# Windowed cross attention: query and key projections as three fp32r products, the norm moved to VectorE, two reloads swapped

## The edit

The key product (from tile 2 on) and the query product (from tile 1 on) become three fp32r products each: weights and rows are split into a rounded part and the rest (hi·hi, hi·lo, lo·hi). ACT makes the rounded parts (`cond_high`, `rows_high`), POOL the rests (`cond_low`, `rows_low`). The norm moves from ACT to DVE and no longer needs `shift`, so POOL has two small operations less. SP waits for POOL's `cond_low` before it reloads `cin`, and issues `cin_v` in front of `xin`. Several semaphores are merged, with the same waits.

```diff
@@ scalar, end of the attention stage @@
-            else:
-                window.apply_norm(1)
...
             if d == DUOS - 2:
-                window.apply_norm(0)
                 window.scale_biases()
+        window.weights_high()
+        window.rows_high(1)
@@ vector, end of the attention stage @@
+            if d == DUOS - 2:
+                window.apply_norm(0)
...
+        window.apply_norm(1)
         y_out(DUOS - 1, 1)
@@ window_phase, sync @@
         def load_key(m):
-            work.wait_full(sp, "K", m - 1)
+            if isinstance(m, int) and m <= 2:
+                work.wait_full(sp, "K", m - 1)
+            else:
+                wait(sp, clo_ready, m - 2)
             sp.dma_start(cin[:], c_t[m]).then_inc(c_loaded, 16)
...
+            if real(i + 1):
+                load_value(i + 1)
             if real(i + 3):
                 load_x(i + 3)
-            if real(i + 1):
-                load_value(i + 1)
@@ gpsimd @@
             pool.tensor_tensor(rstd[:], veps[:], pow_half[:], ALU.pow).then_inc(rstd_done, 1)
-            wait(pool, rstd_done, 3 * m + 1)
-            pool.tensor_tensor(shift[:], mv[:, 0:1], rstd[:], ALU.mult).then_inc(rstd_done, 1)
-            wait(pool, rstd_done, 3 * m + 2)
-            pool.tensor_tensor(shift[:], shift[:], minus[:], ALU.mult).then_inc(rstd_done, 1)
+
+        def weights_low():
+            pool.wait_ge(biases_ready, 3)
+            pool.tensor_tensor(w_hl[1][:], w_sb[:], w_hl[0][:].bitcast(F32), ALU.subtract).then_inc(w_lo, 1)
+
+        def cond_low(m):
+            wait(pool, chi_ready, m - 1)
+            pool.tensor_tensor(c_hl[1][:], cin[:], c_hl[0][:].bitcast(F32), ALU.subtract).then_inc(clo_ready, 1)
+
+        def rows_low(m):
+            wait(pool, xhi_ready, m)
+            pool.tensor_tensor(x_hl[1][:], xln[:], x_hl[0][:].bitcast(F32), ALU.subtract).then_inc(xlo_ready, 1)
...
         def slot(i):
+            if isinstance(i, int) and i == 0:
+                weights_low()
+            elif real(i + 1):
+                cond_low(i + 1)
+            if real(i + 1):
+                rows_low(i + 1)
             if real(i + 2):
                 add_norm(i + 2)
@@ scalar @@
-        def apply_norm(m):
-            wait(act, rstd_done, 3 * m + 3)
-            if not (isinstance(m, int) and m == 0):
-                work.wait_full(act, "Q", m - 1)
-            act.activation(xln[:], xin[:], ACT.Identity, bias=shift[:, 0:1], scale=rstd[:, 0:1])\
-               .then_inc(xln_ready, 1)
+        def rows_high(m):
+            wait(act, xln_ready, m + 1)
+            work.wait_full(act, "Q", m - 1)
+            act.activation(x_hl[0][:], xln[:], ACT.Copy).then_inc(xhi_ready, 1)
+
+        def cond_high(m):
+            wait(act, c_loaded, 16 * m + 16)
+            work.wait_full(act, "K", m - 1)
+            act.activation(c_hl[0][:], cin[:], ACT.Copy).then_inc(chi_ready, 1)
+
+        def weights_high():
+            act.activation(w_hl[0][:], w_sb[:], ACT.Copy).then_inc(biases_ready, 1)
...
             v_out(i, 1)
             if real(i + 2):
-                apply_norm(i + 2)
+                cond_high(i + 2)
+                rows_high(i + 2)
@@ vector @@
+        def apply_norm(m):
+            wait(dve, rstd_done, m + 1)
+            if isinstance(m, int) and m == 1:
+                work.wait_full(dve, "Q", 0)
+            elif not isinstance(m, int) or m > 1:
+                wait(dve, xlo_ready, m - 1)
+            dve.tensor_scalar(xln[:], xin[:], mv[:, 0:1], rstd[:, 0:1], ALU.subtract, ALU.mult).then_inc(xln_ready, 1)
...
             softmax_of(i, 1)
+            if real(i + 2):
+                apply_norm(i + 2)
             if real(i - 1):
                 y_out(i - 1)
@@ tensor @@
         def query(m):
-            wait(pe, xln_ready, m + 1)
             work.wait_free(pe, "Q", m)
-            pe.matmul(work.tile("Q")[:], w_two["q"], xln[:], start=True, stop=True).then_inc(work.full_sem("Q"), 1)
+            if isinstance(m, int) and m == 0:
+                pe.wait_ge(xln_ready, 1)
+                ins = pe.matmul(work.tile("Q")[:], w_two["q"], xln[:], start=True, stop=True)
+            else:
+                if isinstance(m, int):
+                    pe.wait_ge(w_lo, 1)
+                wait(pe, xlo_ready, m)
+                ins = split3(pe, work.tile("Q")[:], split_weights(0), lambda b, k: x_hl[b][:], 1)
...
+            else:
+                wait(pe, clo_ready, m - 1)
+                ins = split3(pe, work.tile("K")[:], split_weights(1), lambda b, k: c_hl[b][:], 1)
+            ins.then_inc(work.full_sem("K"), 1)
```

More of the change, by code:

```diff
@@ L127 @@
 WindowPool = namedtuple("WindowPool", "constants add_norm spread_keys rest")
-WindowAct = namedtuple("WindowAct", "scale_biases apply_norm k_out q_out rest")
-WindowVector = namedtuple("WindowVector", "groups layernorm clear_pads softmax_of rest")
+WindowAct = namedtuple("WindowAct", "scale_biases weights_high rows_high k_out q_out rest")
+WindowVector = namedtuple("WindowVector", "groups layernorm apply_norm clear_pads softmax_of rest")
 WindowTensor = namedtuple("WindowTensor", "key query query_read scores values rest")
@@ L713, in window_phase @@
     bv_diag, bq_scaled, bo_all = sb("bv_diag", [P, P]), sb("bq_scaled", [P, 1]), sb("bo_all", [P, 1])
-    pow_half, eps, minus = (sb(n, [P, 1]) for n in ("pow_half", "eps", "minus"))
+    pow_half, eps = sb("pow_half", [P, 1]), sb("eps", [P, 1])
     carrier = sb("carrier", [P, 1])
@@ L718, in window_phase @@
     stats, mv = sb("stats", [P, 6]), sb("mv", [P, 2])
-    veps, rstd, shift = (sb(n, [P, 1]) for n in ("veps", "rstd", "shift"))
+    veps, rstd = sb("veps", [P, 1]), sb("rstd", [P, 1])
     xln, k_flat = sb("xln", [P, DIM]), sb("k_flat", [P, DIM])
@@ L724, in window_phase @@
     prob = [ctx.enter_context(nc.sbuf_tensor(f"b_prob{i}", [P, 4, 2 * HQ, KROWS], F32, side="right")) for i in range(2)]
+    w_hl = [ctx.enter_context(nc.sbuf_tensor(f"b_w_{part}", [P, 4, P], F32R, side="right")) for part in ("hi", "lo")]
+    c_hl, x_hl = ([ctx.enter_context(nc.sbuf_tensor(f"b_{n}_{part}", [P, DIM], F32R, side="right")) for part in ("hi", "lo")]
+                  for n in ("cin", "xln"))
     mx = sb("mx", [P, 4, 2 * HQ])
@@ L745, in window_phase @@
         sem(n) for n in ("x_loaded", "w_loaded", "bias_loaded", "c_loaded", "cv_loaded"))
-    const_step, band_ready, place_ready, pow_ready = (
-        sem(n) for n in ("const_step", "band_ready", "place_ready", "pow_ready"))
-    pads_zeroed, ones_ready, outside_ready = sem("pads_zeroed"), sem("ones_ready"), sem("outside_ready")
+    const_step, place_ready, pads_zeroed = sem("const_step"), sem("place_ready"), sem("pads_zeroed")
     biases_ready, bo_ready = sem("biases_ready"), sem("bo_ready")
@@ L752, in window_phase @@
     xln_ready = sem("xln_ready")
+    w_lo, chi_ready, clo_ready = sem("w_lo"), sem("chi_ready"), sem("clo_ready")
+    xhi_ready, xlo_ready = sem("xhi_ready"), sem("xlo_ready")
     kmask_ready = sem("kmask_ready")
@@ L818, in constants @@
             if part == 0:
-                pool.memset(pow_half[:], -0.5).then_inc(pow_ready, 1)
-                pool.memset(eps[:], LN_EPS).then_inc(pow_ready, 1)
-                pool.memset(minus[:], -1.0).then_inc(pow_ready, 1)
+                pool.memset(pow_half[:], -0.5).then_inc(const_step, 1)
+                pool.memset(eps[:], LN_EPS).then_inc(const_step, 1)
                 pool.memset(head_of[:], 1.0).then_inc(const_step, 1)
@@ L827, in constants @@
                     pool.memset(kmask[:, :, c], 0.0).then_inc(pads_zeroed, 1)
-                pool.wait_ge(const_step, 3)
+                pool.wait_ge(const_step, 5)
                 pool.affine_select(out=head_of[:], in_=head_of[:], compare_op=ALU.is_ge, fill=0.0, base=0,
                                    pattern=[[-XHD, 2 * XH]], channel_multiplier=1).then_inc(const_step, 1)
-                pool.memset(outside[:, 0, 0:PADL], -1.0).then_inc(outside_ready, 1)
-                pool.memset(outside[:, 1, P - QB + PADL:P], -1.0).then_inc(outside_ready, 1)
-                pool.wait_ge(const_step, 4)
+                pool.memset(outside[:, 0, 0:PADL], -1.0).then_inc(const_step, 1)
+                pool.memset(outside[:, 1, P - QB + PADL:P], -1.0).then_inc(const_step, 1)
+                pool.wait_ge(const_step, 8)
                 pool.affine_select(out=head_of[:], in_=head_of[:], compare_op=ALU.is_ge, fill=0.0, base=XHD - 1,
                                    pattern=[[XHD, 2 * XH]], channel_multiplier=-1).then_inc(const_step, 1)
-                pool.wait_ge(outside_ready, 2)
-                pool.wait_ge(const_step, 5)
+                pool.wait_ge(const_step, 9)
             elif part == 1:
@@ L842, in constants @@
                                        pattern=[[1, KEYS]], channel_multiplier=-1).then_inc(const_step, 1)
-                    pool.wait_ge(const_step, 6 + j)
+                    pool.wait_ge(const_step, 10 + 2 * j)
```

(54 more changed lines are left out.)

## What the kernel has to compute

```python
x = x + _L0_attn_ref(_layernorm(x), ...)             # 32 heads, causal, 64 tokens
x = x + _L0_xattn_ref(_layernorm(x), ctx_4096, ...)  # the stage that the change is in
x = x + _L0_ffn_ref(_layernorm(x), ...)              # shared and routed feed-forward

def _L0_xattn_ref(x, cond, Wq, bq, Wk, bk, Wv, bv, Wo, bo):   # x, cond: [32, C=64, T=512]
    q = _pointwise(Wq, bq, x); k = _pointwise(Wk, bk, cond); v = _pointwise(Wv, bv, cond)
    # k and v padded by 8 before and 7 behind; 8 heads, hd = 8, window W = 16
    dots = jnp.einsum('bhdt,bhdtw->bhtw', qh, k_win) * scale
    attn = jax.nn.softmax(dots, axis=-1)
    out = jnp.einsum('bhtw,bhdtw->bhdt', attn, v_win).reshape(b, C, T)
    return _pointwise(Wo, bo, out)
```

## Where the time went without the edit

| | before |
|---|---|
| time, median of 3 runs | 834.27 us (833.76 to 836.68) |
| the profiled execution: its own time / its span | 835.31 us / 833.6 us |
| busy over the span | PE 774.9 us (93%), DVE 511.4, ACT 435.2, POOL 317.7 |
| granted TensorE clock in the stretch 298 to 536 us | 1.00 |
| busy in one slot, 472.78 to 488.59 us (15.81 us) | PE 15.16, PEld 11.72, DVE 10.72, ACT 12.83, POOL 4.88 |
| PE waits for `cin_v` at the values' matmul (L1099) | 6.4 us in 13 waits |
| norm of 128x512 on ACT (L901) | 813 ns, 16 times |
| copy to fp32r of 128x512 from SBUF on ACT (L1301) | 630 ns |
| `tensor_scalar` norm of 128x512 on DVE (L1523, another stage) | 544 ns |

### Its profile

How to read it: one execution, slowest core, us unless ns; L and a number is a source line. 1 busy time by engine, 2 the same in 40 slices (tenths; PEclk the granted TensorE clock), 3 DMA queues, 4 the chain that set the end, 5 groups by cost and what they waited for, 6 DMA issues and landing times. The chain is left out here.

```text
span 833.6 us, 30456 instructions
## 1 busy us (share of the span) xinstructions
PE 774.9 (93%) x12874; PEld 647.8 (78%) x12874; DVE 511.4 (61%) x1088; ACT 435.2 (52%) x905; POOL 317.7 (38%) x393
## 2 busy tenths in 40 slices
PE   5899999999999789989999999995999999999996
PEld 5788788888888567767777776763898898898894
DVE  5778767788867777666676766633563453354342
ACT  5645344554554468787878878863531321332330
POOL 3523334433432532352232233213543552562462
PEclk9999999999999999999999999997999999999999
DMA  7110202023101112432311322302320220120110
GB/s 277 53 53 27 68 11 77 6 74 129 38 28 40 41 52 91 130 120 68 122 63 63 118 70 79 136 28 95 121 77 1 75 75 17 59 75 0 51 52 25
DMA packets 31454, 58.07 MB, mean 70 GB/s; under 512 B 3872, under 2 KB 4128, under 8 KB 31392
## 3 DMA queue, kind: packets, MB, share of 16 engines
q1 hardware_dynamic: 31392, 57.18, 20.6%
HBM read 44.59 MB, written 12.58 MB: 69 GB/s over the span
## 5 line engine op out<-in xcount | busy, mean ns | idle before, releaser
L287 POOL TENSOR_TENSOR a_stage<-a_stage,a_rs 128x512 f32<-128x512 f32 x64 | 65.8, 1047 | 109.5 <-DVE a_rs L468 109.3
L1002 DVE TENSOR_REDUCE b_mx<-bank 128x8 f32<-128x384 f32 x128 | 67.8, 550 | 23.5 <-PE bank L1131 23.5
L1473 ACT ACTIVATE c_relu<-bank 128x256 f32<-128x256 f32 x64 | 24.3, 380 | 101.2 <-PE bank L119 101.2
L936 ACT ACTIVATE b_probT<-bank 128x512 f32<-128x512 f32 x128 | 66.4, 605 | 20.5 <-PE bank L1144 20.3
L874 POOL TENSOR_TENSOR b_kmask<-b_k_flat,b_place_of 128x1024 f32<-128x1024 f32 x32 | 60.0, 1896 | 37.2 <-PE bank L1131 37.2
L119 PE MATMUL bank<-c_xT_hi,e_up_hi 128*128 128x256 f32 x256 | 72.6, 284 | 1.5 <-DVE c_xT_lo L1528 1.5
L119 PE MATMUL bank<-c_xT_lo,e_up_hi 128*128 128x256 f32 x256 | 72.4, 283 | 0.0
L119 PE MATMUL bank<-c_xT_hi,e_up_lo 128*128 128x256 f32 x256 | 72.3, 283 | 0.0
L341 ACT ACTIVATE a_stage<-a_stage 128x512 f32<-128x512 f32 x64 | 40.1, 630 | 52.9 <-DVE a_stage L460 52.4
L1006 DVE TENSOR_TENSOR b_prob<-bank,b_mx 128x384 f32<-128x384 f32 x128 | 67.5, 548 | 0.0
L1144 PE MATMUL bank<-ident,b_prob 128*128 128x128 f32 x512 | 63.9, 278 | 1.9 <-ACT b_oT L941 1.8
(11 more groups left out here) (201 smaller groups left out, 2114.5 us busy)
## 6 DMA issues: line engine op xcount, KB each, us to landing
a_xin<-in_x SPq DMA_DIRECT2D x8, 512.0 KB, 3.9
a_xres<-in_x SPq DMA_DIRECT2D x16, 256.0 KB, 3.3
after_attention<-a_yo SPq DMA_DIRECT2D x16, 256.0 KB, 2.0
b_xin<-after_attention SPq DMA_DIRECT2D x16, 256.0 KB, 2.7
b_xres<-after_attention SPq DMA_DIRECT2D x16, 256.0 KB, 3.6
b_cin<-in_ctx SPq DMA_DIRECT2D x16, 256.0 KB, 3.2
b_cin_v<-in_ctx SPq DMA_DIRECT2D x16, 256.0 KB, 2.8
after_window<-b_yo SPq DMA_DIRECT2D x16, 256.0 KB, 3.0
```

The costliest lines, as they stand in the source:

```text
L287: pool.tensor_tensor(prob[:, r], prob[:, r], rs[:, r].unsqueeze(2).to_broadcast([P, GH, SEQ]), ALU.mult).then_inc(prob_ready, 1)
L936: act.activation(probT[:, r], work.tile(u)[:].rearrange("p (g t) -> p g t", t=P), ACT.Copy)\
L1002: dve.tensor_reduce(mx[:, r, :], scores_of(r), AX_X, ALU.max).then_inc(mx_ready, 1)
```

## Expected

PE was taken to set the cross attention's pace, busy 15.16 us of a 15.81 us slot. The terms 7 + 4.6 - 0.8 gave about 11 us; with some waits longer, the forecast was 822.5 us, range 818.5 to 830.

## Timing with the edit

Run time went down by 1.0%.

| | before | after |
|---|---|---|
| time, median | 834.27 us (5 runs, 832.85 to 837.88) | 827.23 us (5 runs, 825.49 to 827.98) |
| ratio after / before | | 0.990, 95% interval 0.988 to 0.993 |
| the profiled execution: own time / span | 835.31 / 833.6 us | 825.49 / 823.7 us |
| one steady slot of the loop | 15.95 us (mean of 10) | 14.90 us |
| busy in a slot | PE 15.16 of 15.81 | PE 14.58 of 14.90, DVE 11.32, ACT 13.05, POOL 7.00 |

The change makes the kernel 1.0% faster (0.7 to 1.2%). The profiled execution of after is the fastest of its five, so the two traces stand 9.9 us apart and the medians 7.0.

A forecast was written before the change was run, and what follows sets the result against it.

The forecast's parts named there:

- The reload term: Cross attention: padded cond rows issued before the row load remove 13 waits of PE, 0.55 us or longer; 7 us saved.
- The product term: Cross attention's key and query products: three fp32r products take about 0.70 us against 0.86, 29 times; 4.6 us saved.
- What is added is mostly off the path: Cross attention slots: new work on ACT, DVE and POOL mostly arrives in time, so PE is not held up.
- key chain: Cross attention, tightest supply: rest of cond rows ready at about 491.0, PE wants it at 492.04; about 1 us left.
- The start of the stage: Start of the cross attention: weight split and later rounding on ACT may cost 0.5 to 1 us once.

## Afterwards

### Why the prediction was right, and where it erred

The forecast was 822.5 us (818.5 to 830, faster with a chance of 0.87); measured were 827.2 against 834.3 us. Direction and range held, the size was too large by 4.7 us.

**The main cause, as forecast: TensorE's order sets the slot of the cross attention, and the change takes 1.05 us out of it, 15.95 to 14.90 us.** Two parts, each shown alone. With only the order of two loads swapped in the kernel before, the slot fell to 15.26 us: 0.69 us was TensorE's wait for the padded cond rows. With single fp32 products put back into the changed kernel the slot was 15.27 us: 0.37 us is the products. (A slot is the loop's work on one tile, from the start of its scores to the start of the next tile's. It has two half slots, one for each half of the scores.)

**The reload term was too small, and part of its reason incomplete.** I took 7 us for 13 waits; 0.69 us times 13 is 9.0, because the wait of 0.55 us that I read was one of the shorter ones (that very slot took 15.81 us, and the mean was 15.95). Besides, a half slot of 10.46 us in which ACT waited for a load of up weights became 8.20; it did so with the swap alone as well. I put the gain down to the swap. That is right for the kernel before, but in the changed kernel it was not needed: with the swap undone the slot was still 14.90 us, because the norm on DVE is done in the middle of the slot and frees the rows' buffer early. Either of the two edits removes the wait.

**The product term was near in sum (4.6 us forecast, 5.3 measured), with its parts off.** I scaled three products of 256 columns to 0.70 us against 0.86; they take 0.78, that is 0.31 + 0.23 + 0.24 from start to start, since the first one is slower. The trace of before had this already, in the attention stage, in products of the same 512 columns:

```profile
284.11 0.50 PE L119 MATMUL bank<-a_wo_hi,a_oT_hi 128*128 128x512 f32 x1
284.45 0.40 PE L119 MATMUL bank<-a_wo_lo,a_oT_hi 128*128 128x512 f32 x1
284.69 0.39 PE L119 MATMUL bank<-a_wo_hi,a_oT_lo 128*128 128x512 f32 x1
```

The first start there is 0.34 us ahead of the second, the second 0.24 ahead of the third. The other part of the gain I had not seen: the first matmul starts 0.07 to 0.08 us sooner behind the transposes. An fp32 matmul followed the start of its weight load by 0.10 us (492.04 after 491.94), an fp32r one by 0.03 (473.53 after 473.50). Another 0.05 us behind the key product (2.54 against 2.59 us from the values' matmul to the next scores) is not explained. The Trainium skill, page "FP8 and Floating Point Precision", section "TensorE Precision Notes", says that true FP32 takes four passes through the array; three products should then need three quarters of one fp32 product, by estimate 0.65 us for 0.86. The trace agrees in direction and shows 0.78.

**The step that failed: "What is added is mostly off the path", with about 1 us of slack left on the key chain (ACT rounds the cond rows, POOL subtracts, TensorE multiplies).** In the steady slot it held (0.97 us by the trace). It failed in slot 4, the fifth of the stage, where POOL, behind whose order the rest of the cond rows now stands, still had a weight split of the next stage to do, and that waited for ACT. TensorE waited 2.8 us, and in the profiled execution the granted clock was 0.50 for the other 5.6 us of that half slot, which took 11.98 us. Moving that one subtraction behind the cond rows gave 6.70 us and a kernel of 822.3 us. I had read only a steady slot of POOL and not its first ones. In a kernel with the same wait and no fall of the clock the half slot took 9.72 us, so about 3.0 us is the wait and 2.3 us the clock. Together they are 5.3 us, as much as the three-part products save: with single fp32 products and no splits at all, and the other two edits kept, the kernel took 825.4 us, 0.987 of before (0.984 to 0.990), where the changed kernel is at 0.990 (0.988 to 0.993).

**The start of the stage cost 3.0 us, not 0.5 to 1, and not for my reason.** I expected the weight split and the later roundings to cost it. Without any split the stage still started at 293.9 us, against 291.5 before. What the traces show is a pause of TensorE of 0.9 us inside the attention scores, for which the profile names no releaser, and 13 us later a granted clock of 0.50 for 6.8 us. The pause makes 0.7 us of the 3.0 and the clock 2.3. Both stand in all five kernels with the norm on DVE. The fall stands in neither of the two with the norm on ACT, though TensorE has the same waits before it. Why TensorE pauses, and whether the norm's move to DVE is its cause, stays open: the evidence is seven traces of as many kernels.

The sum with measured terms: -9.0 for the reload, -5.3 for the products (15 times 0.16 and 14 times 0.21), -2.1 for the up weights' load (10.46 to 8.37 us with the swap alone), +5.3 for slot 4, +3.0 for the late start are -8.1 us. The medians give -7.0 and the ratio's interval a gain of 6.2 to 10.2. (The 5.3 us of slot 4 is against 6.70, the half slot without the wait.) The two traces stand 9.9 us apart, and the sum does not match them part by part. From the last scores to the end, before took 2.5 us longer, most of it in 3.4 us at a clock of 0.50 that after does not have there; the first four half slots gained nothing (35.7 and 36.0 us), and in after they hold a pause of TensorE of 1.75 us with no releaser in the profile. The kernel without splits and the one with the swap alone had the same fall behind the last scores, so I count it to the single execution and not to the change.

### What to carry to other kernels

- When work of an engine moves onto the critical path's supply, read that engine's whole order, the odd slots first: a 2.4 us job that had been free for the old kernel cost 5.3 us once something urgent stood behind it.
- A wait can have two independent cures. Here an earlier norm and another order of loads each removed the same 0.69 us per slot, and only undoing one of them in the finished kernel shows that it adds nothing.
- A wait of TensorE can cost more than its length: 2.8 us of idle time cost 3.0 us with the clock held and 5.3 us where the clock fell.
- Take a change apart and measure each part in the finished kernel. Here its largest part, the split products, saved 5.3 us and lost 5.3 us in the profiled execution, which the 1.0% of the whole does not show.

### What the runs showed of the hardware

- With the same wait of 2.8 us the granted clock fell to 0.50 for 6.8 us in one kernel and stayed at 1.00 in another with the same order on TensorE, and one kernel's runs took 824.0 us at a mean clock of 0.990 and 830.3 us at 0.981. The Trainium skill, page "TensorE: Matmul & The Clock Gate", section "What's actually happening", says that the window in which the activity is watched runs freely, so that the moment of the rise to full clock shifts with where in it the first matmul lands. The difference between these falls would fit that, and no run here isolates it.
- TensorE pauses at fixed places of its program for which the profile names no releaser. In six of the seven traces it did so 11 matmuls before the end of one group of scores: for 0.34 us in the kernel with the swap alone, for 0.89 us in the changed one, for 0.89 to 1.16 us in the other four. The kernel before ran through there.
- DVE's norm of 128x512 took 0.70 us in the steady slot, where the same operation took 0.54 in another stage. It had room: DVE's idle time before the output addition fell from 1.88 to 1.11 us.
